# Turning finished blocks back in groups of two in the second pass of a graph kernel

### Which function is being tuned?

```python
h = relu(layernorm(x))                                   # 4096 x 128
out1 = mlp1((2 + eps1) * (adj @ h))                      # adj is 4096 x 4096, three relu layers
out2 = mlp2((2 + eps2) * (adj @ x2))
x = x + concat(out1, out2) @ Wm.T + bm
h = relu(layernorm(x))
node = h @ W1                                            # 4096 x 16
y = einsum('nk,nkf->nf', node, einsum('nc,kcf->nkf', h, W2))
x = x + relu(adj @ y + node @ b)                         # the second pass over adj
```

### What does the change do?

Blocks 0 and 1 are turned back together after the first chunk of block 4 (before: block 0 ahead of the last chunk of the opening, block 1 after the first of block 4); 2 and 3 after its tenth chunk (before: after the fourth and the eighth); 4 and 5 after the second chunk of block 6 (before: 4 in block 5 and 5 in block 6). Block 6 is turned back where it was. The copies out of blocks 2 and 3, the finishing of blocks 0, 1, 2 and 4 and the stores are moved, and TensorE waits for the copy out at the start of blocks 4, 6 and 7.

```diff
--- before.py
+++ after.py
@@ -379,9 +379,9 @@
                     sp.wait_ge(pair_done, BLOCKS * BANKS)
                 if c % 2 == 1:
                     load_long(OPEN, CHUNKS - 4 + c // 2)
-            second_pass_block(OPEN + 1, 1, {4: (0, 0), 6: (1, 1), 15: (2, 0)})
-            for b in range(OPEN + 2, BLOCKS):
-                second_pass_block(b, b % 2, {3: (b - 3, 1 - b % 2)})
+            second_pass_block(OPEN + 1, 1, {6: (0, 0), 9: (1, 1)})
+            second_pass_block(OPEN + 2, 0, {1: (2, 0), 3: (3, 1)})
+            second_pass_block(OPEN + 3, 1, {9: (4, 0)})
             store(BLOCKS - 3, 1)
             store(BLOCKS - 2, 0)
             store_half(BLOCKS - 1, 1, 0)
@@ -628,13 +628,10 @@
             for c in range(CHUNKS):
                 second_hi_part(OPEN, c)
 
-
                 if c < 2:
                     take_accy(acc_open[c], c, used_at(c, CHUNKS - 1))
-                if c == 3:
-                    take_accy(acc_open[2], 0, used_at(OPEN - 1, CHUNKS - 1))
-                if c == 5:
-                    take_accy(acc_open[3], 1, (OPEN + BLOCKS) * CHUNKS + 2)
+                if c in (5, 6):
+                    take_accy(acc_open[c - 3], 1 - c % 2, (OPEN + BLOCKS) * CHUNKS + 2)
 
             def second_pass_block(b, parity):
 
@@ -918,17 +915,17 @@
 
             for c in range(CHUNKS):
                 adj_lo_part(OPEN + BLOCKS, c, raw=long_ring(c))
-                if c == 3:
+                if c == 5:
                     finish(0, 0)
-                if c == 5:
+                if c == 8:
                     finish(1, 1)
-                if c == 13:
+                if c == 15:
                     finish(2, 0)
 
             def second_pass_block(b, parity):
                 for c in range(CHUNKS):
                     adj_lo_part(b + BLOCKS, c, raw=long_ring(c))
-                    if c == 1:
+                    if c == (7 if b == OPEN + 2 else 1):
                         finish(b - 2, parity)
                     if b == BLOCKS - 1 and c == 5:
 
@@ -1130,21 +1127,26 @@
                 second_pass_chunk(acc_open[b], c, at, BLOCKS * CHUNKS + at)
                 for step in work.get(at, []):
                     step()
-                if at == OPEN_STEPS - 2:
-                    turn_back(0, 0)
+
+            pe.wait_ge(accy_out, 1)
             for c in range(CHUNKS):
                 second_pass_chunk(acc_y[0], c, c, (OPEN + BLOCKS) * CHUNKS + c)
                 if c == 0:
+                    turn_back(0, 0)
                     turn_back(1, 1)
-                if c == 3:
+                if c == 9:
                     turn_back(2, 0)
-                if c == 7:
                     turn_back(3, 1)
 
             def second_pass_block(b, parity):
+                if b > OPEN + 1:
+
+                    pe.wait_ge(accy_out, b - 1)
                 for c in range(CHUNKS):
                     second_pass_chunk(acc_y[parity], c, c, (b + BLOCKS) * CHUNKS + c)
-                    if c == 1:
+                    if b == OPEN + 2 and c == 1:
+                        turn_back(b - 2, parity)
+                    if b > OPEN + 1 and c == 1:
                         turn_back(b - 1, 1 - parity)
 
             for b in range(OPEN + 1, BLOCKS):
```

### What did one profiled run look like?

The page is one execution under the profiler, slowest core; times in us unless marked ns, Lnnn a source line. Parts: engine busy times, 40 slices in busy tenths (PEclk is TensorE's granted clock), DMA queues, the critical chain, the costliest instruction groups (busy, mean ns, idle before and its releaser), DMA issues.

```text
span 686.3 us, 10002 instructions
## 1 busy us (share of the span) xinstructions
PE 681.8 (99%) x3102; PEld 563.1 (82%) x3102; DVE 556.4 (81%) x1078; ACT 391.7 (57%) x536; POOL 14.8 (2%) x35
## 2 busy tenths in 40 slices
PE   9999999999999999999999999999999999999998
PEld 5788888888888888888888888888888888888886
DVE  6986679569866976886697679679988999999996
ACT  5887433641653364245427433744887767877774
POOL 0100000000000000000000000000001000000000
DMA  8995543553345245434524543585699999999961
GB/s 332 412 358 175 162 149 119 168 179 114 122 154 182 92 153 159 146 114 161 183 94 151 165 148 115 172 297 174 212 337 399 333 315 313 419 412 414 414 263 31
DMA packets 47546, 151.15 MB, mean 220 GB/s; under 512 B 5104, under 2 KB 9360, under 8 KB 47520
## 3 DMA queue, kind: packets, MB, share of 16 engines
q1 hardware_dynamic: 46144, 146.56, 60.1%
q0 software_dynamic: 1376, 4.29, 1.6%
HBM read 144.54 MB, written 6.29 MB: 220 GB/s over the span
## 4 chain that ended last, share of the span: by engine, by line
PE 99%; POOL 0%; DVE 0%; issue 0%; POOLq 0%
PE bank L959 29%; PE bank L961 29%; PE bank L960 29%; PE bank L1015 2%; PE bank L1054 2%; PE bank L1004 2%; PE bank L1002 2%; PE bank L1001 2%; PE bank L1029 1%; PE bank L1074 1%; PE bank L1022 1%; PE bank L1116 0%; PE bank L1165 0%; PE bank L1158 0%; DVE normed L948 0%; PE bank L1087 0%
## 5 line engine op out<-in xcount | busy, mean ns | idle before, releaser
L660 DVE TENSOR_TENSOR adj_lo<-adj_raw,adj_hi 128x1024 fp32r<-128x1024 f32 x220 | 264.6, 1221 | 41.9 <-ACT adj_hi L432 39.4
L432 ACT ACTIVATE adj_hi<-adj_raw 128x1024 fp32r<-128x1024 f32 x188 | 197.9, 1063 | 155.0 <-PE bank L961 153.3
L959 PE MATMUL bank<-adj_hi,h_hi 128*128 128x512 f32 x504 | 199.5, 396 | 0.0
L961 PE MATMUL bank<-adj_hi,h_lo 128*128 128x512 f32 x504 | 196.6, 390 | 0.0
L960 PE MATMUL bank<-adj_lo,h_hi 128*128 128x512 f32 x504 | 196.5, 390 | 0.0
L961 PEld LDWEIGHTS bank<-adj_hi,h_lo 128*128 128x128 f32 x504 | 94.6, 188 | 19.9
L959 PEld LDWEIGHTS bank<-adj_hi,h_hi 128*128 128x128 f32 x504 | 94.8, 188 | 19.1 <-DVE adj_lo L660 0.3
L960 PEld LDWEIGHTS bank<-adj_lo,h_hi 128*128 128x128 f32 x504 | 94.8, 188 | 18.6
L959 PE MATMUL bank<-adj_hi,x_hi 128*128 128x512 f32 x248 | 97.1, 392 | 0.0
L961 PE MATMUL bank<-adj_hi,x_lo 128*128 128x512 f32 x248 | 96.7, 390 | 0.0
L960 PE MATMUL bank<-adj_lo,x_hi 128*128 128x512 f32 x248 | 96.6, 389 | 0.0
(11 more groups left out here) (116 smaller groups left out, 576.5 us busy)
## 6 DMA issues: line engine op xcount, KB each, us to landing
adj_raw<-adj_t SPq DMA_DIRECT2D x224, 512.0 KB, 4.4
more_raw<-adj_t SPq DMA_DIRECT2D x32, 512.0 KB, 8.7
x_kept<-x_new POOLq DMA_DIRECT2D x8, 256.0 KB, 2.7
node_b_kept<-node_b_new POOLq DMA_DIRECT2D x8, 256.0 KB, 3.0
x<-x_kept SPq DMA_DIRECT2D x8, 256.0 KB, 4.0
node_b<-node_b_kept SPq DMA_DIRECT2D x8, 256.0 KB, 5.1
staged<-x SPq DMA_DIRECT2D x7, 256.0 KB, 9.4
y<-x SPq DMA_DIRECT2D x3, 512.0 KB, 11.1
```

What stands on the lines that cost most here:

```text
L432: nc.scalar.activation(adj_hi[:, c % RING, :], adj_raw[:, c % RAW_RING, :], ACT.Copy).then_inc(hi_ready, 1)
L660: nc.vector.tensor_tensor(adj_lo[:, c % RING, :], adj_raw[:, c % RAW_RING, :] if raw is None else raw, adj_hi[:, c % RING, :].bitcast(F32) ...
L959: nc.tensor.matmul(acc, hi, right_hi, start=start, stop=False)
L961: return nc.tensor.matmul(acc, lo, right_hi, start=False, stop=stop)
```

### What were the times without the change?

| what | value |
|---|---|
| median time | 687.61 us |
| profiled execution, its own time | 688.0 us |
| profiled execution, span | 686.3 us |
| TensorE busy | 681.8 us, 99% |
| VectorE busy | 556.4 us, 81% |
| ScalarE busy | 391.7 us, 57% |
| granted TensorE clock, mean | 1.0 |
| DMA in 589.6 to 612.5 us | 414 GB/s |

### What did the forecast say?

TensorE was taken to bound the second pass. Waits of some 0.3 and 0.5 us against 0.15 us saved: net plus 0.6 us less noise, or 0.3 us with a slightly longer lead; 687.9 us, range 687.1 to 688.9.

### Faster or slower?

The kernel needs nearly the same time, 0.17% more.

The changed kernel takes 689.44 us (median of 22 runs, 688.49 to 689.98) where the kernel before takes 688.1 us (22 runs, 687.58 to 688.76): ratio 1.0017, 95% interval 1.0011 to 1.0024. The medians differ by 1.3 us; by the ratio, which compares all the runs, it is 1.2 us. The profiled execution of the changed kernel took 688.59 us, with a span of 686.9 us.

What follows compares the result with a forecast made beforehand.

Steps and rivals of the forecast that it cites:

- the 0.2% that was given a chance of 0.88: Whole kernel: time stays within 0.2% of the kernel before, chance 0.88; faster had 0.03, slower 0.09.
- TensorE sets the end, and what it waits for counts in full: Second pass: TensorE bounds it, with matrix multiplications following each other every 0.227 us and 21.8 us per block.
- Grouping saves 0.15 us, since the transposes themselves stay: Turning back in the second pass: transposes of about 0.11 us each stay; three entries fewer save 0.15 us.
- 0.05 us a group: Turning back on TensorE: estimated fixed rest of one entry and exit, saved by a group of eight, 0.05 us.
- Two waits, at chunk 9 of block 4 and at chunk 2 of block 5: Close finishes use up VectorE's lead: TensorE waits some 0.3 us at chunk 9, 0.5 us in the next block.
- the waits for the copies out: Second pass: ScalarE's copies out and the early waits are over before TensorE comes to them, so no cost.
- The sum: VectorE's lead, at most about 1.5 us: a finish costs 1.1 us at once, 0.22 us a chunk is won back.
- The net loss: Second pass: TensorE's waits against the saving by grouping, net plus 0.6 us less noise.
- 0.3 us with a slightly longer lead: Second pass: net loss of 0.3 us instead of 0.6 us if VectorE's lead over TensorE is slightly longer.
- The way to a much slower kernel, a late store ahead of the fourth finish: Store before the fourth finish lands late, VectorE stalls another 1.5 us, time 689.5 us; slower had chance 0.09.

### Why was the prediction wrong?

The forecast was 687.9 us, range 687.1 to 688.9, and the kernel took 689.44 us. The ratio of 1.0017 is still within the 0.2% that was given a chance of 0.88, though its interval reaches beyond. The kernel with blocks turned back in groups of two is slower by 1.3 us by the medians (689.44 against 688.1 us; ratio 1.0017, 1.0011 to 1.0024, which is 0.8 to 1.7 us), and by 1.02 us in the second pass of the traces; the rest, some 0.3 us of the medians' difference, no trace shows. The main cause is where VectorE's finishing was put. VectorE makes the low part of each chunk ahead of TensorE; two finishes came so close that this lead was used up, and TensorE waited for the low part of chunk 9 of block 4 (0.49 us lost) and of chunk 2 of block 5 (0.64 us). Before the change, finishes that stood as close had TensorE's pauses for turning back about them, and TensorE waited for none. With all turning back still in groups of two, but the finishes (and with them one group and one store) moved to where the lead is whole, both waits are gone and the kernel takes 687.61 us, ratio 0.9995 (0.9986 to 1.0005); with nothing grouped and two finishes put two chunks apart, the kernel before gets a wait of 0.63 us and a ratio of 1.0011.

- **TensorE sets the end, and what it waits for counts in full: right.** The waits lost 1.12 us, and the second pass of the trace got 1.02 us longer.
- **Grouping saves 0.15 us, since the transposes themselves stay: borne out, as far as one trace of each kernel goes.** Without the waits the second pass is 0.16 us shorter for three groups fewer; the times of the runs can't tell this from nothing (ratio 0.9986 to 1.0005). The forecast gave no row for its 0.05 us a group, and looked for it in the wrong place. A group of eight adds 0.89 us and a group of four 0.45 over the two steps around it, so nothing is saved there. The multiplications behind a group of four then go a little slower for a while (590.48 to 592.79 in ten steps is 2.31 us, not 2.27); counted over twelve steps a group of four has cost 0.47 to 0.50 us and one of eight 0.89 to 0.92, so joining two saves about 0.06 us.
- **Two waits, at chunk 9 of block 4 and at chunk 2 of block 5: both came, there and nowhere else; the waits for the copies out, which were forecast to cost nothing, stretched no step. The sizes were too small:** 0.3 and 0.5 us were forecast, 0.49 and 0.64 us measured. The sum had the low parts' lateness right: they were ready 0.33 us (604.25 against 603.92) and 0.48 us (618.06 against 617.58) after they were due. It put at nothing what a wait costs besides: the multiplication starts 0.04 us after the subtraction's end, and the next step is 0.33 us instead of 0.23, some 0.15 us for each wait.
- **The net loss, 0.8 us of waits less 0.15 us saved, drawn down to "0.3 us with a slightly longer lead": this is the step that failed.** The sum gave 0.65 us, which is 688.26 us from the median known then; the forecast was put at 687.9 instead, with no row for a longer lead. The lead was no longer than the 1.5 us of the sum: the low part of chunk 15 of block 4 was ready at 612.0 (610.77 plus 1.23 us) and due at 613.5 (the 617.58 of chunk 2, less 18 steps of 0.227). In place of a net 0.3 us the trace shows 1.12 us of waits and a net 1.02 us.
- **The median to start from moved too:** the first three runs of the kernel before had 687.61 us, all 22 have 688.1 us. That is 0.5 us of the miss of 1.5 us: from there the sum of 0.65 us gives 688.75 us, inside the range. The discount made 0.35 us of the miss, the 1.02 us of the trace is 0.37 us more than the sum, for the most part by the restarts, and some 0.3 us is what the trace doesn't show.
- **The lead at chunk 9 hangs on something else that the sum left out: the load of chunk 6.** With block 0 finished earlier and nothing else changed there, TensorE still lost 0.44 us; by the trace ScalarE stood 0.66 us for that load and VectorE 0.98 us for ScalarE, so the lead was 0.8 us when block 1's finish came. The copy out of block 3 was suspected next and isn't needed for it: with it moved, 0.36 us was lost, and chunks 6 and 7 both waited for loads. Only moving the finish of block 1 from chunk 8 to chunk 11 took the wait away. How much the copy adds by itself stays open, and that an earlier load would do is not shown.
- **The way to a much slower kernel, a late store ahead of the fourth finish: it did not come.** The two operations of that finish follow each other (615.51 plus 0.68 us, then 616.22), so nothing waited for a store.

### What carries over to other kernels?

An engine that works ahead through a ring has a lead, and a lead is a budget in microseconds: the ring's slots, less the one in use, times the consumer's step, less the chain that refills a slot. Here it was 1.5 us (three times 1.36, less 0.30, 1.06 and 1.23 us); extra work of 1.33 us costs 1.1 us of it at once and comes back at 0.22 us a chunk. So by this sum, an estimate, the next piece of extra work belongs five or more chunks later, or behind a pause of the consumer, and later still where a load is known to come late. In the runs two and three chunks were too few, five with a late load too, and six and eight cost nothing. When work is regrouped on the engine that sets the end, lay out the side engines' extra work anew with this sum, and don't round a wait down: each also cost a restart of some 0.15 us.

### What did the runs show of the hardware?

Eight transposes of 128x128 in a row push the multiplications behind them back by 0.89 us (four: 0.45 us), 0.11 us each, though each record is 272 ns long. The Trainium skill ("TensorE: Matmul & The Clock Gate", Part 4: PE-mode transpose) gives about 275 ns for one in a kernel; the 272 ns of the records agree, but in a row their price on TensorE is the 0.11 us each.

The first multiplication after a wait or a group of transposes takes about 0.1 us longer to its successor (0.31 to 0.35 us instead of 0.227), whether the engine stood or only changed its kind of work; for a group this is part of the 0.45 and 0.89 us. The granted clock is 1.00 in all these profiles from 585 to 685 us, the level of 2.4 GHz, so none of this is the clock.
